# Window attention with the softmax's subtraction and exponential in two parts and the output matmuls in two parts

### What is the reference?

```python
xs = jnp.roll(x, (-DISP, -DISP), axis=(1, 2))
q, k, v = jnp.split(xs @ w_qkv, 3, axis=-1)
...
q, k, v = (to_win(q), to_win(k), to_win(v))
dots = jnp.einsum('bhwid,bhwjd->bhwij', q, k) * SCALE
dots = dots + pos_emb[_REL[..., 0], _REL[..., 1]]
...
attn = jax.nn.softmax(dots, axis=-1)
out = jnp.einsum('bhwij,bhwjd->bhwid', attn, v)
...
out = out @ w_out + b_out
```

### What does the change do?

The subtraction of the maximum is done in two instructions of 12 rows (588 elements per partition) each, with a semaphore of its own for the first (`suba`). The exponential is done in two instructions in the same way; the first waits for `suba`, the second for `sub`. The copy of the transposed probabilities of heads 0 and 1 raises a new semaphore `pth`. The output matmuls of heads 0 and 1 for the first 8 windows (16 of 48) wait for `pth` and not for `pts`; the other 32 wait for `pts`, and are issued in the order head 2 of window w, heads 0, 1 and 2 of window w+8. The arithmetic is the same.

```diff
--- before.py
+++ after.py
@@ -48,6 +48,7 @@
     CG = 4
     C1 = C + 1
     NG = C // CG
+    EH = HEADS * NP // 2
 
     ctx = ExitStack()
     with ctx:
@@ -205,7 +206,7 @@
 
         LN = "mean cen sq var vs std rec nt1 nt2 rstd "
         la = phase("la", "sum " + LN)
-        at = phase("at", "xa xs t1 xt q qs k kb v vs s sx mx sub exp ls rl pr pta pt pts o os y yb")
+        at = phase("at", "xa xs t1 xt q qs k kb v vs s sx mx suba sub exp ls rl pr pta pt pth pts o os y yb")
         ga = phase("ga", "pz part csum cmax avgp avg maxt max h1 h1r h2 h2r z zb e e1 g gbc gp gate")
         fa = phase("fa", "gm ga t xt h h16 hr hq y y16 yb x")
         fb = phase("fb", "t xt h h16 hr hq y y16 yb x")
@@ -823,7 +824,9 @@
                 v.wait_ge(at["sx"], n + 2)
                 nc.vector.tensor_reduce(mx[:, :], flat, AX.X, ALU.max).then_inc(at["mx"], 1)
                 v.wait_ge(at["mx"], n + 2)
-                nc.vector.tensor_tensor(flat, flat, bc(mx[:, :], TOK), ALU.subtract).then_inc(at["sub"], 1)
+                for part, done in ((slice(0, EH), "suba"), (slice(EH, 2 * EH), "sub")):
+                    nc.vector.tensor_tensor(flat[:, part, :], flat[:, part, :], bc(mx[:, part], TOK), ALU.subtract)\
+                        .then_inc(at[done], 1)
 
             def norm(n):
                 v.wait_ge(at["exp"], n + 2)
@@ -1231,14 +1234,17 @@
                      ps[:, 0:2, 0:NW // 4 * INNER]).then_inc(at["vs"], 1)
 
             def exps(n):
+                flat = sx[:, :, :, :].rearrange("p h j k -> p (h j) k")
+                a.wait_ge(at["suba"], n + 2)
+                a.wait_ge(at["pt"], n + 1)
+                nc.scalar.activation(pr[:, 0:EH, 0:TOK], flat[:, 0:EH, :], ACT.Exp)
                 a.wait_ge(at["sub"], n + 2)
-                a.wait_ge(at["pt"], n + 1)
-                nc.scalar.activation(pr[:, :, 0:TOK], sx[:, :, :, :].rearrange("p h j k -> p (h j) k"), ACT.Exp).then_inc(at["exp"], 1)
+                nc.scalar.activation(pr[:, EH:2 * EH, 0:TOK], flat[:, EH:2 * EH, :], ACT.Exp).then_inc(at["exp"], 1)
 
             def probs(n):
                 a.wait_ge(at["pta"], n + 2)
                 a.wait_ge(at["o"], n + 1)
-                copy(pT[:, 0:2, :, :].rearrange("p h j q -> p h (j q)"), ps[:, 2:4, :])
+                copy(pT[:, 0:2, :, :].rearrange("p h j q -> p h (j q)"), ps[:, 2:4, :]).then_inc(at["pth"], 1)
                 a.wait_ge(at["pt"], n + 2)
                 copy(pT[:, 2, :, :].rearrange("p j q -> p (j q)"), ps[:, 7, :]).then_inc(at["pts"], 1)
 
@@ -1526,16 +1532,26 @@
                 i.then_inc(at["pt"], 1)
 
             def outputs(n, par):
-                p.wait_ge(at["pts"], n + 2)
+                def window(w, h):
+                    x, e = w // 2, w % 2
+                    r = slice(PAD * e, PAD * e + TOK)
+                    return mm(ps[HD * h:HD * (h + 1), 2 + e, x * TOK:(x + 1) * TOK],
+                              vs[r, par, x, HD * h:HD * (h + 1)],
+                              pT[r, h, x // 2, PAD * (x % 2):PAD * (x % 2) + TOK], start=True, stop=True)
+
+                p.wait_ge(at["pth"], n + 2)
                 p.wait_ge(at["vs"], n + 2)
                 p.sem_inc(s_apart, 1)
-                for w in range(NW):
-                    x, e = w // 2, w % 2
-                    r = slice(PAD * e, PAD * e + TOK)
-                    for h in range(HEADS):
-                        i = mm(ps[HD * h:HD * (h + 1), 2 + e, x * TOK:(x + 1) * TOK],
-                               vs[r, par, x, HD * h:HD * (h + 1)],
-                               pT[r, h, x // 2, PAD * (x % 2):PAD * (x % 2) + TOK], start=True, stop=True)
+                for w in range(NW // 2):
+                    window(w, 0)
+                    window(w, 1)
+                p.wait_ge(at["pts"], n + 2)
+                p.sem_inc(s_apart, 1)
+                for w in range(NW // 2):
+                    window(w, 2)
+                    window(NW // 2 + w, 0)
+                    window(NW // 2 + w, 1)
+                    i = window(NW // 2 + w, 2)
                 i.then_inc(at["o"], 1)
 
             def project(n):
```

### What did one profiled run look like?

How to read it: one execution, slowest core, us unless ns; L and a number is a source line. 1 busy time by engine, 2 the same in 40 slices (tenths; PEclk the granted TensorE clock), 3 DMA queues, 4 the chain that set the end, 5 groups by cost and what they waited for, 6 DMA issues and landing times.

```text
span 4737.2 us, 156148 instructions
## 1 busy us (share of the span) xinstructions
PE 4217.3 (89%) x55480; PEld 2746.5 (58%) x55480; DVE 3725.7 (79%) x7139; ACT 3272.5 (69%) x6414; POOL 821.7 (17%) x1024
## 2 busy tenths in 40 slices
PE   3835899988998899988999889998899899999996
PEld 2714755566555755567555665566655575556554
DVE  4877967787887878879788888878788797885556
ACT  3634767666886768857787668866688676886775
POOL 4101200121112201132010311122111220111104
PEclk9956999988999989989899889998899898999996
DMA  3000000000001000010000100000000100000000
GB/s 57 1 0 1 1 1 0 3 19 1 8 9 26 2 4 7 7 25 1 5 7 7 24 1 7 7 23 7 2 8 7 25 1 4 7 7 6 9 7 24
DMA packets 29189, 43.77 MB, mean 9 GB/s; under 512 B 10633, under 2 KB 24777, under 8 KB 28937
## 3 DMA queue, kind: packets, MB, share of 16 engines
q1 hardware_dynamic: 24624, 40.32, 3.4%
q10 hardware_dynamic: 2744, 0.01, 0.0%
q0 software_dynamic: 1568, 0.03, 0.0%
HBM read 21.05 MB, written 19.27 MB: 9 GB/s over the span
## 4 chain that ended last, share of the span: by engine, by line
PE 62%; DVE 22%; issue 7%; ACT 5%; ACTq 1%; DVEq 1%; POOL 1%; DMA 0%; POOLq 0%; SPq 0%
PE ps L1616 9%; PE ps L1628 8%; PE ps L1594 8%; PE ps L1631 7%; PE ps L1610 5%; PE ps L1648 5%; PE ps L1641 4%; DVE scratch L826 4%; DVE mx L824 4%; DVE scratch L817 4%; DVE ls L830 3%; ACT pr L1236 3%; PE ps L664 2%; PE ps L678 2%; PE ps L682 2%
## 5 line engine op out<-in xcount | busy, mean ns | idle before, releaser
L1199 ACT ACTIVATE gs<-ps 128x448 f32<-128x448 f32 x448 | 241.9, 540 | 488.7 <-PE ps L1631 488.3
L1199 ACT ACTIVATE scratch<-ps 128x512 f32<-128x512 f32 (+3 forms) x512 | 398.0, 805 | 203.2 <-PE ps L1523 194.7
L750 POOL COPY ysl<-arena 112x192 f32 (+1 forms) x448 | 178.2, 398 | 2037.6 <-PE ps L1594 2012.9
L1292 ACT ACTIVATE he<-ps 64x448 f32<-64x448 f32 x896 | 478.3, 534 | 32.8 <-PE ps L1610 20.4
L917 DVE COPY us<-ps 128x448 f32<-128x448 f32 x448 | 278.4, 622 | 265.3 <-PE ps L1594 254.4
L1616 PE MATMUL ps<-us,c_w 49*128 49x448 f32 x1792 | 478.8, 609 | 0.0
L1594 PE MATMUL ps<-upT_s,ysl 112*128 112x224 f32 x1792 | 466.8, 385 | 2.4 <-issue 2.4
L1295 ACT ACTIVATE hs<-ps 128x448 f32<-128x448 f32 x896 | 438.3, 541 | 19.7 <-PE ps L1616 9.1
L1628 PE MATMUL ps<-hs,c_w2q 128*64 128x448 f32 x1792 | 443.4, 574 | 2.3 <-ACT he L1292 1.9
L1631 PE MATMUL ps<-he,c_w2q 128*64 128x224 f32 x3584 | 419.4, 355 | 0.0
L1631 PEld LDWEIGHTS ps<-he,c_w2q 128*64 128x64 f32 x3584 | 260.4, 139 | 255.2 <-issue 213.4
(11 more groups left out here) (178 smaller groups left out, 9085.3 us busy)
## 6 DMA issues: line engine op xcount, KB each, us to landing
out<-ostage SPq DMA_DIRECT2D x91, 144.0 KB
xi<-in_x SPq DMA_DIRECT2D x24, 504.0 KB
xi<-in_x SPq DMA_DIRECT2D x8, 450.0 KB
out<-ostage SPq DMA_DIRECT2D x91, 19.5 KB
xi<-in_x SPq DMA_DIRECT2D x24, 68.2 KB
out<-xb SPq DMA_DIRECT2D x3, 504.0 KB
out<-ostage SPq DMA_DIRECT2D x91, 4.5 KB
arena<-in_pos ACTq DMA_DIRECT2D x49, 0.2 KB
```

Source lines behind the costliest of these rows:

```text
L1199: return nc.scalar.activation(dst, src, ACT.Copy)
L1292: nc.scalar.activation(he[r, par, x, :, :], ps[r, 3:5, 0:W2], ACT.Square).then_inc(ma["hs"], 1)
```

### How fast was the old version?

| | |
|---|---|
| median of 3 runs | 4741.0 us (4738.85 to 4745.84) |
| profiled execution, its own time | 4739.24 us |
| its span | 4737.2 us |
| TensorE busy | 4217.3 us (89%) |
| VectorE busy | 3725.7 us (79%) |
| ScalarE busy | 3272.5 us (69%) |
| GpSimd busy | 821.7 us (17%) |
| granted TensorE clock, 1000 to 1120 us (strips of the second image) | 1.00 |
| granted TensorE clock, 980 to 990 and 990 to 1000 us (its first strips) | 0.50, 0.78 |

### What did the forecast say?

VectorE was taken to bound the attention strips. 104 looped strips at 0.31 us gave 32 us, the first strips of the images about 1 us: 4741 - 33 = 4708 us, range 4697 to 4724 us.

### Did it help?

The kernel needs nearly the same time, 0.25% more.

The changed kernel takes 4754.52 us (median of 8 runs, 4750.09 to 4762.06) against 4742.92 us for the kernel before in the same session. The ratio is 1.0025, 95% interval 1.0016 to 1.0033: slower by 0.25%, where 4708 us was forecast. The profiled execution spans 4749.4 us against 4737.2 us, with TensorE busy 4263.7 us, VectorE 3744.9 us, ScalarE 3295.6 us and GpSimd 764.1 us. GpSimd does the same work as before in 57.6 us less; that is the first sign of where to look.

What follows compares the result with a forecast made beforehand.

Steps and rivals of the forecast that it cites:

- VectorE as the bound of the strips: In the 128 attention strips VectorE runs back to back except for 0.30 us, and stays the bound after the change.
- The duration of the halved exponential: Second exponential on ScalarE: starts about when the second subtraction ends, takes some 0.7 us, half of 1.21 plus a fixed part.
- The price of the second subtraction: VectorE's split subtraction: halves of about 0.77 us, two in overlap 1.46 us, 0.07 us more than whole.
- The cover by `pooled`: VectorE's unrelated maximum covers 1.05 us of the exponential, more than the second half needs, so the sum's 0.30 us wait goes.
- The 8.64 us of the forecast: Time of a looped strip after the forecast net gain of 0.31 us per strip, from 8.95 us before.
- TensorE's slack: Scores end about 0.3 us before VectorE is free; starting a third of the outputs early removes 0.4 us of 0.58 us wait.
- The named way to the other side: Output passes at half rate cost TensorE about 1.1 us, making it the bound: 0.3 us more per strip, 4772 us; slower overall 0.05.

### Why was the prediction wrong?

**VectorE as the bound of the strips: right for the kernel before and the changed one.** The loop of one strip ran on VectorE at 8.95 us, with 0.30 us in which the sum waited for the exponential. With only the output matmuls in two parts the strip stayed at 8.95 us.

**The duration of the halved exponential, forecast at some 0.7 us: right.** Each half took 0.71 us, and the second one started right after the second subtraction.

**The price of the second subtraction: wrong, and this is the main cause of the measured outcome.** The forecast took 0.07 us for it, on the footing that each half takes 0.77 us. The second half took 1.32 us, and the two together 2.03 us, so the split cost 0.65 us. GpSimd's addition for a later strip starts just ahead of the second half. In these traces VectorE's subtraction, with both inputs in SBUF, and GpSimd's addition held each other up: the later of the two took 0.55 to 0.67 us longer than alone, about until the other was done. Before, GpSimd met one subtraction of 1.38 us and had to wait for its end (1.42 us for an addition of 0.75 us); then it delayed `pooled` by 0.55 us, which stood under the exponential and cost nothing. The split opened a boundary, GpSimd got in there, and the same 0.55 us fell on the second subtraction, on which the second exponential and the whole chain hang. So the strip went from 8.95 to 9.08 us instead of 8.64. The Trainium skill states the contention in "SBUF — State Buffer", section "Who interferes with whom": a VectorE instruction with two SBUF inputs contends with a GpSimd instruction that reads SBUF, and "Issue order, not op shape, decides who blocks"; the trace agrees, with 1.32 against 0.77 us for VectorE and 1.42 against 0.75 us for GpSimd.

Two things show it. In the last two strips of each image GpSimd has no addition left, and there the changed kernel's halves took 1.45 us together, though the first exponential reads the tile beside the second half as in the other strips. And with GpSimd's addition held back until the second subtraction is done, the halves took 1.45 us in the looped strips too, the strip 8.70 us, and the kernel 4722.5 us against 4739.0 (ratio 0.9968, 0.9953 to 0.9982); the same hold in the kernel before changed nothing (1.0004, 0.9994 to 1.0013).

**The cover by `pooled`: misread.** The forecast counted 1.05 us of work under the exponential. It was 0.50 us of work and 0.55 us of waiting for GpSimd. There were signs: the instruction that adds the projection's bias has as many elements, 336, and took 0.50 us, and so did `pooled` itself in the last strips of each image. So the wait of the sum didn't go, as the forecast had it, but stayed at 0.35 us in the changed kernel, as 0.50 us don't cover an exponential of 0.71.

**The 8.64 us of the forecast: close where the collision is absent, but partly by luck.** The last strip of most images took 8.62 us. From the start of the subtraction to the sum the gain there was 0.43 us (2.65 to 2.22), not the 0.31 of the forecast; part of it was lost again further down the strip, where the next bias addition started 0.52 us after the projection's instead of 0.42.

**TensorE's slack: the direction was right, the size too large.** The forecast gave the two-part outputs 0.4 us of shorter chain. The first third did start early (the wait ahead of it fell from 0.58 to 0.18 us), but its 32 passes were done in 0.35 us and the others then waited 0.14 us for the second copy, and the passes came every 11 ns instead of 9.3. The gain was 0.18 us: with GpSimd's addition held back, the strip took 8.88 us with whole outputs and 8.70 us with outputs in two parts. As VectorE stayed the bound in the changed kernel, that gain wasn't seen in its looped strips. With the addition held back VectorE wasn't the only bound any more: the next bias addition started 0.18 us later than its own order allowed, behind the scores.

**A cost that the forecast left out: the longer program.** In four images VectorE stood still for about 2 us ahead of the first bias, with nothing in the profile to wait for; this made the heads of the images 7.2 us longer, of 12.2 us between the profiles. The longer looped strips were 7.7 us, the first strips gave 2.2 us back, and the rest nearly cancels. With one semaphore instruction a strip added to the kernel before, and the subtraction whole, the same stretch grew by the same 7.2 us. So it comes from the length of VectorE's program, most likely from the loading of its instructions. These are the four images to which VectorE's loop jumps back; and in each of the four standstills a transfer of 8 KB of instructions ran (at 2108.46 us for 0.51 us, for one), while before one like it started just as the bias did (at 2103.42). But whose instructions these were, and that their arrival ended the wait, isn't shown. The Trainium skill, in "Runtime: NRT & Kernel Launch", section "Instruction fetch mechanics", says that branching breaks the sequential prefetch of instructions and that a jump to a place that isn't loaded makes the engine wait for its fetch. The place of the standstills, behind such a jump, agrees with that; the fetch as their cause is an inference.

**The named way to the other side** (TensorE made the bound by outputs at half the rate) didn't come. With only the outputs in two parts the strips were unchanged, while the kernel lost 0.18% (interval 0.09 to 0.28), in other stages by its profile, for a reason that these runs leave open.

### What carries over to other kernels?

Before splitting a VectorE instruction with two SBUF inputs, look what GpSimd has ready during it. Here the long instruction pushed the collision behind its end, onto one that had time to spare; the split one let the other engine in between, ahead of the critical half. If the order matters, make GpSimd's instruction wait for the last half: that brought the changed kernel from 0.25% slower than the kernel before to 0.32% faster. And compare the durations of rows of equal shape first, those of one line above all: the excess of one may be a wait that the profile doesn't show as idle time, as 0.55 of the 1.05 us of `pooled` were.

### What did the runs show of the hardware that was not expected?

- The collision of VectorE and GpSimd makes rows longer and shows no idle time: 0.77 to 1.32 us for a half subtraction, 0.75 to 1.42 us for the addition. The later one is held up for slightly less than the rest of the other's instruction: 0.55 us of 0.70, and 0.67 us of 0.81. A reduction with one input didn't take part: it took 1.38 us with GpSimd's addition beside it.
- VectorE stood still for 2.0 us more at one place of its program when the program had one more instruction in each strip, whichever instruction that was, a subtraction or a semaphore's.
- A semaphore instruction of its own between two dependent VectorE instructions cost 0.1 us a strip (8.95 to 9.06 us).
